# The second norm's mean taken out through the output weight, and a new order on three engines

**Profile.** The page is one execution under the profiler, slowest core; times in us unless marked ns, Lnnn a source line. Parts: engine busy times, 40 slices in busy tenths (PEclk is TensorE's granted clock), DMA queues, the critical chain, the costliest instruction groups (busy, mean ns, idle before and its releaser), DMA issues.

```text
span 160.0 us, 1975 instructions
## 1 busy us (share of the span) xinstructions
PE 134.7 (84%) x697; PEld 105.0 (66%) x697; DVE 126.2 (79%) x240; ACT 78.4 (49%) x148; POOL 22.4 (14%) x35
## 2 busy tenths in 40 slices
PE   7999979546999877999999999989999524695993
PEld 7867757434769755777777766876777323594781
DVE  0307789999859999379999998899468996999943
ACT  3012421971327428474068600855669869872600
POOL 3000000000000000000000000000008989780000
PEclk9999999996899996899999999999999975559999
DMA  5999970000000000000000000000000000000004
GB/s 174 378 400 424 412 296 4 0 0 0 2 0 0 0 4 2 0 0 0 0 0 0 4 0 0 0 0 6 0 0 0 0 0 0 4 0 0 0 0 148
DMA packets 3176, 9.03 MB, mean 56 GB/s; under 512 B 480, under 2 KB 992, under 8 KB 2912
## 3 DMA queue, kind: packets, MB, share of 16 engines
q1 hardware_dynamic: 3024, 8.91, 14.4%
q10 hardware_dynamic: 144, 0.01, 0.1%
HBM read 8.34 MB, written 0.59 MB: 56 GB/s over the span
## 4 chain that ended last, share of the span: by engine, by line
DVE 39%; PE 36%; ACT 11%; POOL 7%; issue 6%; DVEq 0%; POOLq 0%; ACTq 0%
PE ps L1012 13%; PE ps L1261 4%; PE ps L1256 4%; PE ps L1021 4%; PE ps L1257 4%; PE ps L1107 3%; POOL arena L305 3%; PE ps L1104 3%; DVE mx L957 3%; DVE xk L652 2%; DVE ffn_raw L584 2%; DVE ffn_int L562 2%; DVE bmax L548 2%; DVE dm L646 2%; POOL arena L313 2%
## 5 line engine op out<-in xcount | busy, mean ns | idle before, releaser
L1104 PE MATMUL ps<-mean_w 128*128 128x128 f32 x144 | 22.0, 318 | 3.7 <-POOL arena L329 1.4
L1104 PEld LDWEIGHTS ps<-mean_w 128*128 128x128 f32 x144 | 21.1, 232 | 4.6 <-POOL arena L329 1.8
L305 POOL TENSOR_SCALAR arena<-arena,fac 128x576 int16<-128x576 f32 x5 | 5.9, 1182 | 118.3 <-DVE fac L880 118.3
L1012 PE MATMUL ps<-xk,wkey 128*128 128x288 f32 x64 | 18.5, 442 | 2.0 <-ACT front L424 2.0
L1012 PEld LDWEIGHTS ps<-xk,wkey 128*128 128x128 f32 x64 | 12.8, 204 | 6.7 <-ACT front L424 3.2
L1195 PE MATMUL ps<-front,wval 128*128 128x288 f32 x64 | 16.3, 408 | 0.3 <-DVE front L736 0.3
L499 ACT ACTIVATE arena<-ps,wrow 128x288 f32<-128x288 f32 x24 | 11.6, 499 | 6.6 <-PE ps L1261 6.6
L1195 PEld LDWEIGHTS ps<-front,wval 128*128 128x128 f32 x64 | 12.1, 190 | 4.0 <-DVE front L736 0.8
L1256 PE MATMUL ps<-x_hi,ffn_hi 128*128 128x288 f16 x48 | 12.8, 286 | 0.3 <-DVE x_hi L898 0.3
L1257 PE MATMUL ps<-x_hi,ffn_lo 128*128 128x288 f16 x48 | 12.7, 286 | 0.0
L1012 PE MATMUL ps<-xk,wk 128*128 128x288 f32 x16 | 6.0, 536 | 4.7 <-DVE xk L652 4.7
(11 more groups left out here) (161 smaller groups left out, 306.1 us busy)
## 6 DMA issues: line engine op xcount, KB each, us to landing
wkey<-wkey_dram SPq DMA_DIRECT2D x1, 1024.0 KB, 10.7
wval<-wval_dram SPq DMA_DIRECT2D x1, 1024.0 KB, 12.7
front<-patches_dram SPq DMA_DIRECT2D x3, 288.0 KB, 4.0
front<-patches_dram SPq DMA_DIRECT2D x1, 864.0 KB, 8.2
front<-wtok_dram SPq DMA_DIRECT2D x3, 256.0 KB, 3.3
ffn_raw<-wgate_dram SPq DMA_DIRECT2D x1, 768.0 KB, 6.5
ffn_raw<-wup_dram SPq DMA_DIRECT2D x1, 768.0 KB, 14.1
ffn_raw<-wdown_dram SPq DMA_DIRECT2D x1, 768.0 KB, 15.4
```

What stands on the lines that cost most here:

```text
L305: pool.tensor_scalar(dst[:, m, :], src[:, m, :], fac[:, i:i + 1], 0.0, ALU.mult, ALU.add)\
L1012: last = pe.matmul(dst, w[:, k, m * P:(m + 1) * P], src[:, c, k, :], start=(k == 0), stop=(k == blocks - 1))
L1104: pe.matmul(ps[:, b, 0:P], mean_w[:, :], mean_w[:, :], start=True, stop=True)
```

**Timings so far.**

- Time, median of 3 runs: 161.26 us (161.25 to 161.71)
- The profiled execution: 161.82 us, span 160.0 us
- Busy share of the span: PE 84%, VectorE 79%, ScalarE 49%, GpSimd 14%
- Mean granted TensorE clock: 0.936 of full
- Matmul records / VectorE / ScalarE instructions: 697 / 240 / 148
- HBM traffic: 8.34 MB read, 0.59 MB written

**Reference program.**

```python
h = _L0_tok_ref(x, L0_tok_W, L0_tok_b)                  # patch embedding
h = h + _L0_attn_ref(_layernorm(h, axis=-1), ...)       # attention and gated block
h = h + _L0_ffn_ref(_layernorm(h, axis=-1), ...)        # quantised feed-forward
```

```python
        x = x + rwkv @ Wo.T
        h = layer_norm(x, ln2_w, ln2_b)
        hh = time_shift(h)
        xk = h * ffn_tmk + hh * (1 - ffn_tmk)
        xr = h * ffn_tmr + hh * (1 - ffn_tmr)
        kk = jnp.square(jax.nn.relu(xk @ Wkey.T))
        kv = kk @ Wval.T
        x = x + jax.nn.sigmoid(xr @ Wrec.T) * kv
```

**Change tried.** The mean of `x0 + rwkv @ Wo.T` over the features is the mean of the product alone, since `x0` has none. So the row sums of the output weight are taken once (`out_centre`), a weight with its row means subtracted replaces `wo`, and a second one, `wo_mean`, holds the row means in every column (`centre_out`, on ScalarE). `residual` then gives the deviation directly, into `dev`; `mean2`, `deviation(1, c)` and the fold for chunk 1's mean are gone. The mean itself, one number per token, is made by two matmuls per chunk with `wo_mean` (`out_means`), kept in `lnr` (`out_mean`), and added to `h` only ahead of the last output (`add_mean`); the third norm doesn't see a number that all features of a token share. `normalise(1, c)` writes `xv`, as `dev` is still needed for `hx`.

The lists of VectorE, ScalarE and TensorE are also put into a new order, of which the main moves are: `round_weights(0)` and `deviation(0, 1)` ahead of the first scan, chunk 1's first norm further ahead, `half_var(0, 0)` ahead of the second embedding, `receptance_head(1, .)` ahead of `value_head(1)`, `values(0, 0, 0, 4)` ahead of the last keys, the `quotient(1)` behind five relus, `rescale(2)` and `normalise(2, 0)` behind `channel_out(1)`. All eight hidden squares of chunk 0 and seven of chunk 1 stay on ScalarE.

```diff
-        OB, MEAN2, VAR2, RECB, KEYB, VALB = (4, 0), (6, 0), (7, 1), (4, 0), (2, 3), (6, 4)
+        OB, VAR2, RECB, KEYB, VALB = (4, 0), (7, 1), (4, 0), (2, 3), (6, 4)
         MEAN3, VAR3 = (6, 2), (7, 3)
-        MEAN, VAR = (MEAN1, MEAN2, MEAN3), (VAR1, VAR2, VAR3)
+        OMB = (6, 0)
+        MEAN, VAR = (MEAN1, None, MEAN3), (VAR1, VAR2, VAR3)
...
+            def centre_out():
+                act.wait_ge(wo_shift_ready, 1)
+                for k in range(FB):
+                    act.activation(wo_mean[:, k, :], mean_w[:, :], ACT.Copy, scale=wo_sum[:, k:k + 1])\
+                        .then_inc(wo_mean_ready, 1)
+                    act.activation(wo[:, k, :], wo[:, k, :], ACT.Identity, bias=wo_shift[:, k:k + 1])\
+                        .then_inc(wo_ready, 1)
+
+            def out_mean(c):
+                act.wait_ge(omean_done, c + 1)
+                act.activation(lnr[:, c, 1, :], bank(OMB[c]), ACT.Copy).then_inc(omean_ready, 1)
...
+            centre_out()
             key_out(0)
+            square(0, 1)
             value_out(0)
+            rstd(0, 1)
+            soft_abs(0, 0)
             exps01(0)
-            square(0, 1)
-            soft_abs(0, 0)
             gain_out(0)
             soft_exp(0, 0)
-            rstd(0, 1)
+            quotient(0)
+            key_out(1)
             soft_log(0, 0)
-            quotient(0)
+            soft_abs(0, 1)
             sigmoid_out(0, 0)
-            key_out(1)
+            soft_exp(0, 1)
+            square(1, 0)
             value_out(1)
-            square(1, 0)
-            soft_abs(0, 1)
             rstd(1, 0)
+            gain_out(1)
             exps01(1)
-            gain_out(1)
-            soft_exp(0, 1)
             soft_log(0, 1)
+            out_mean(0)
             sigmoid_out(0, 1)
+            soft_abs(1, 0)
             relu(0, 0)
+            relu(0, 1)
+            relu(0, 2)
+            square_hidden(0, 0)
+            square_hidden(0, 1)
+            relu(0, 3)
+            square_hidden(0, 2)
+            relu(0, 4)
+            square_hidden(0, 3)
             quotient(1)
-            for m in range(1, HK):
-                relu(0, m)
-                if m == 2:
-                    soft_abs(1, 0)
-                if m == 3:
-                    soft_exp(1, 0)
-                if m == 4:
-                    soft_log(1, 0)
-                if m - 1 < ACT_SQ[0]:
-                    square_hidden(0, m - 1)
-            if ACT_SQ[0] == HK:
-                square_hidden(0, HK - 1)
+            square_hidden(0, 4)
+            relu(0, 5)
+            relu(0, 6)
+            square_hidden(0, 5)
+            square_hidden(0, 6)
+            relu(0, 7)
+            square_hidden(0, 7)
             square(1, 1)
             rstd(1, 1)
+            out_mean(1)
+            soft_exp(1, 0)
+            soft_log(1, 0)
             sigmoid_out(1, 0)
+            relu(1, 0)
             soft_abs(1, 1)
-            relu(1, 0)
+            relu(1, 1)
+            square_hidden(1, 0)
+            relu(1, 2)
+            square_hidden(1, 1)
+            relu(1, 3)
             soft_exp(1, 1)
-            for m in range(1, HK):
-                relu(1, m)
-                if m == 1:
-                    soft_log(1, 1)
-                if m == 3:
-                    sigmoid_out(1, 1)
-                if m == 4:
-                    square(2, 0)
-                if m - 1 < ACT_SQ[1]:
-                    square_hidden(1, m - 1)
+            relu(1, 4)
+            soft_log(1, 1)
+            relu(1, 5)
+            square_hidden(1, 2)
+            square_hidden(1, 3)
+            relu(1, 6)
+            relu(1, 7)
+            square_hidden(1, 4)
+            square_hidden(1, 5)
+            square_hidden(1, 6)
+            sigmoid_out(1, 1)
+            square(2, 0)
+            weights_out(0, 1)
             rstd(2, 0)
...
             def round_weights(i):
                 w3 = ffn_raw[:, i, :].rearrange("p (n q) -> p n q", q=QB)
                 q3 = ffn_int[:, :].rearrange("p (n q) -> p n q", q=QB)
+                if i:
+                    dve.wait_ge(wq_ready, i)
...
-                dst = tmp if n == 0 else dev
+                dst = (tmp, xv, dev)[n]
...
+                if n == 1 and j == 1:
+                    dve.wait_ge(omean_done, c + 1)
...
-                    t = x0[:, c, b, :]
-                    dve.tensor_tensor(t, t, bank(OB[c] + b), ALU.add).then_inc(x1_ready, 1)
+                    last = dve.tensor_tensor(dev[:, c, b, :], x0[:, c, b, :], bank(OB[c] + b), ALU.add)
+                    if b == 0 and (1, c) in HALVED:
+                        last.then_inc(dev_half_ready, 1)
+                last.then_inc(dev_ready, 1)
...
             def hx(c):
-                dve.wait_ge(x1_ready, FB * (c + 1))
-                dve.tensor_tensor(cols(h, c), cols(h, c), cols(x0, c), ALU.add).then_inc(hx_ready, 1)
+                dve.wait_ge(dev_ready, CH + c + 1)
+                dve.tensor_tensor(cols(h, c), cols(h, c), cols(dev, c), ALU.add).then_inc(hx_ready, 1)
+
+            def out_centre():
+                dve.wait_ge(dma["in_wo"], 16)
+                dve.tensor_reduce(wo_sum[:, :], wo[:, :, :], AX.X, ALU.add).then_inc(wo_sum_ready, 1)
+                dve.wait_ge(wo_sum_ready, 1)
+                dve.tensor_scalar(wo_shift[:, :], wo_sum[:, :], -1.0 / D, None, ALU.mult).then_inc(wo_shift_ready, 1)
+
+            def add_mean(c):
+                dve.wait_ge(h2_ready, FB * (c + 1))
+                dve.wait_ge(omean_ready, c + 1)
+                dve.tensor_tensor(cols(h, c), cols(h, c), twice(lnr[:, c, 1, :]), ALU.add).then_inc(h3_ready, 1)
...
             block_maxima(0)
+            out_centre()
             block_scales(0)
-            dve.wait_ge(const_ready, 9)
             normalise(0, 0)
+            outer_norm(0)
             affine(0, 0)
             shift(0, 0)
             mix(0, 0, 0)
             mix(0, 0, 1)
             mix(0, 0, 2)
-            outer_norm(0)
+            round_weights(0)
+            deviation(0, 1)
             maxima(0)
             first_maxima(0)
-            deviation(0, 1)
+            bonus_exponents(0)
             exponents(0)
-            bonus_exponents(0)
-            row_scales(0)
+            normalise(0, 1)
+            affine(0, 1)
             arrival(0)
+            shift(0, 1)
             weight_state(0)
+            mix(0, 1, 0)
+            denominator(0)
+            mix(0, 1, 1)
+            mix(0, 1, 2)
             value_state(0)
-            normalise(0, 1)
-            denominator(0)
-            affine(0, 1)
-            shift(0, 1)
             logsig(0, 0)
-            mix(0, 1, 0)
             numerator(0)
-            mix(0, 1, 1)
             scaled(0)
             rwkv(0)
-            mix(0, 1, 2)
             maxima(1)
+            first_maxima(1)
             residual(0)
-            deviation(1, 0)
-            first_maxima(1)
+            bonus_exponents(1)
             exponents(1)
-            bonus_exponents(1)
             normalise(1, 0)
             affine(1, 0)
             shift(1, 0)
             mix(1, 0, 0)
+            logsig(0, 1)
             mix(1, 0, 1)
-            logsig(0, 1)
+            outer_norm(1)
+            weight_state(1)
             arrival(1)
-            weight_state(1)
             value_state(1)
             denominator(1)
+            row_scales(0)
             numerator(1)
             scaled(1)
             rwkv(1)
-            outer_norm(1)
-            hx(0)
+            block_maxima(1)
             residual(1)
-            fold_tokens(1, 1)
-            round_weights(0)
-            deviation(1, 1)
-            hx(1)
+            block_scales(1)
             fold_squares(1, 1)
             rescale(0)
-            logsig(1, 0)
             normalise(1, 1)
             affine(1, 1)
             shift(1, 1)
             mix(1, 1, 0)
             mix(1, 1, 1)
-            block_maxima(1)
+            hx(0)
+            logsig(1, 0)
+            round_weights(1)
+            row_scales(1)
             channel_out(0)
-            fold_tokens(2, 0)
-            block_scales(1)
-            round_weights(1)
+            block_maxima(2)
+            block_scales(2)
+            fold_tokens(0)
             logsig(1, 1)
             deviation(2, 0)
-            row_scales(1)
+            square_relu(1, 7)
+            row_scales(2)
+            hx(1)
             rescale(1)
+            round_weights(2)
             fold_squares(2, 0)
-            block_maxima(2)
-            block_scales(2)
-            round_weights(2)
-            for m in range(ACT_SQ[1], HK):
-                square_relu(1, m)
+            channel_out(1)
+            rescale(2)
+            deviation(2, 1)
             normalise(2, 0)
-            dve.wait_ge(norm_ready, 2 * CH + 1)
-            dve.tensor_reduce(mx[:, 0, 0:1], cols(dev, 0), AX.XY, ALU.max, apply_absolute_value=True)\
-                .then_inc(mx_ready, 1)
-            row_scales(2)
```

(115 more changed lines are left out.)

48 lines of the change are left out of this document (29 added, 19 removed).

**Effect.** Change in run time: -3.7%.

The changed kernel takes **155.71 us** (median of 4 executions, 155.32 to 158.24) against 161.49 for the kernel before in the same comparison (161.25 to 161.83): a ratio of 0.963, interval 0.960 to 0.967. The forecast was 157.8, with a range from 155.8: faster, as forecast, but by 5.8 us in place of 3.5, just outside the range.

The account below looks back on a forecast made before the run. VectorE was taken to bound 20 to 44 us, waits between engines 54 to 71 us. Terms -0.3 + 1.4 - 2.2 - 3.9 + 1.5 = -3.5 us gave 157.8 from a median of 161.26, range 155.8 to 160.4.

Parts of the forecast that it names:

- the clock between the chunks: TensorE ahead of chunk 1's key product: 2.9 us of idle, then half clock under that product, +1.4 (bounds 0 and 1.7).
- the clock stays up: Rival: TensorE keeps full clock after the 2.9 us of idle between the chunks; -4.9, 156.4 us, chance 0.27.
- Keys and values: Gated block's products: 44.3 us become 40.5 with no wait above 0.2, -3.9, half of it the idle of 1.97.
- First scan: VectorE's front: rounding and a deviation ahead of the scan start it at 25.4 in place of 23.98, +1.4.
- the slower rival: VectorE work behind arrival(0) waits for exps01(0), which hangs on a chain over three engines; some 162 us, chance 0.07.
- The output product: End of chunk 0's first part: starts at 42.75 for 43.19 at full clock; residual's second half then gives -0.3.
- The second norm: Chunk 0, ahead of the gated block: shorter norm starts the first gated product at 51.5 for 54.03, another -2.2.
- The end of the stage: Last value to last local maximum's end: 8.2 us of VectorE work, before 6.65, with rescale(2) moved there; +1.5.
- The tail: Two additions of 0.68 inside VectorE's 1.83 us wait for the last products: cost nothing, without that cover 1.4.
- The rival of ScalarE or VectorE pacing the keys: Gated block: ScalarE delays over 0.3 stop TensorE, half the 3.9 is lost; 159.8 us, chance 0.16.

Follow-up runs that it names:

- r_again: The changed kernel run again without any change: 158.41, 158.96, 158.17 and 155.61 us, a median of 158.29.
- e_warm: 22 warming matmuls in place of 12 ahead of chunk 1's key product, against the changed kernel: 156.33 us, ratio 0.970 to the kernel before.

**Why the prediction was wrong.**

**The step that failed is the clock between the chunks**: half clock was taken as likeliest after an idle of 2.9 us, at +1.4. The idle was forecast well (2.81), but by their spans 8 of 12 executions kept the clock (one of the eight and two of the four others were traced). The rival "the clock stays up" is what came out, at 155.3 to 155.9 for its 156.4. The argument had three rows of idle, 3.81 and 1.97 us with half clock behind them and 1.73 without, and placed 2.9 by its length alone; here one length is followed by either clock, so the chance of the kept clock was set too low.

**Its price was mis-sized as well**: +1.4 forecast, 2.7 measured (spans 156.4 and 153.7; 2.6 without the two ends). One product at half speed was counted, with 3.85 us and 0.3 of room; two were, the first took 4.18 and put 1.93 of wait into VectorE's list, and the second holds `sigmoid_out(0, 0)` behind `soft_abs(0, 1)`.

**Keys and values were mis-sized the other way**: -3.9 forecast. From the gated block's first product to the last value it was 44.3; it is 39.1 (51.52 to 82.72 + 7.92), so **-5.2**. The list was right and no wait appeared; the unit was wrong. 0.25 per record came from 4.53 / 18, which holds the last record's full length; between starts 32 records take 82.24 - 74.48 = 7.76, 0.2425 each, where the list has 8.1. And the list as printed (three times 2.0, four times 8.1, and 2.5) adds up to 40.9 us, not 40.5: added rightly the term would have been -3.4, and further off. Nor was the loss of the kernel before only the idle of 1.97 and the half clock behind it. Its chunk 1 also lost time in short waits, here under keys and values:

```profile
80.73 4.04 PE L1012 MATMUL ps<-xk,wkey 128*128 128x288 f32 x16
85.09 4.43 PE L1012 MATMUL ps<-xk,wkey 128*128 128x288 f32 x16
89.84 3.56 PE L1195 MATMUL ps<-front,wval 128*128 128x288 f32 x14
```

At full clock the second 16 records of keys take 0.39 more than the first, and the 14 of values 3.89 to the next start (93.73 in the earlier trace rows) for 3.40 at 0.2425 each. The new order has no such wait.

The two sizes nearly cancel where the clock is lost (158.3 forecast for the profiled execution, counted from 161.82; 158.24 measured): that agreement is luck. Where the clock is kept, the choice alone would have given 156.4, inside the range; it is the second size that took the time just below it (-4.9 forecast with the clock kept, -6.3 between the profiles, 161.82 to 155.48). And which kind the median of four falls on is chance as far as these runs show: in `r_again` it is 158.29, close to the forecast, with the same two sizes wrong.

**What was right.** First scan 25.33 and 25.14 for 25.4. `arrival(0)` without a wait in its row, so the slower rival had no place. The output product at 42.87 for 42.75 with the clock up. The second norm: first gated product 51.52 for 51.5, 2.51 earlier than 54.03. The end of the stage 8.0 (90.64 to 98.64) for 8.2, though not for the reason given: with `rescale(2)` gone it stays as long, since chunk 0's reciprocal root, made behind the last values, is then waited for. The tail: 1.83 of wait became 1.42 of additions and 0.52. The rival of ScalarE or VectorE pacing the keys is excluded by TensorE's 38.98 busy of 39.0 (its 160 records make 38.8 us at 0.2425 each).

**Where the gain comes from.** The kernel before has the two kinds too: in 2 of its 43 executions beside these runs the mean clock is 0.956, as in the usual execution of the changed one, and their spans are 156.3 and 156.4. Three more with 0.946 have 157.5 to 157.6, between these and the usual ones with 0.925 to 0.936. Against the two, 153.7 to 154.0 is only 2.5 us better. So more than half of the 5.8 us between the medians seem to be stretches at half clock and the waits that hang on them, which the new order mostly no longer has. That is a comparison of executions, of which the two at 0.956 were not traced, and not an experiment that sets the clock.

**What to carry to other kernels.**

An idle of TensorE of two to three microseconds should be priced as a chance of half clock with everything queued behind the slow products; with the idle filled by matmuls over data that is there anyway, no execution was of the longer kind. Price a long product by the distance between starts of its records, not by a group's length over its count. Taking steps out of a chain is worth what the order on the other queues lets it be: here the removal alone gave 0.5 us in its trace, with another product in front of the variance. And where times of one kernel differ by 2 us, compare traces between two marks inside the span, outside of which the change does nothing.

**What was not expected of the hardware.**

The same idle of 2.81 us is followed by a granted clock of 1.00 or of 0.50, in the same program; a cause was not found. In the feed-forward part the clock falls to half in every trace, and where it does so is worth 0 to 2.0 us at the end (55.0 and 57.0 us from the last maximum on).

In the profiles of the kernels that hold both parts of the change VectorE idles 0.5 us ahead of `rwkv(0)` with itself as the releaser (0.52 in the row at 41.97), although its own instruction ahead had begun 1.28 earlier and lasts 0.76; in the kernel before and in the two with one part alone it doesn't. Left open.

With ten more narrow warming matmuls (20 records) the time outside the span is 1.84 to 2.94 in `e_warm`, up to 1.1 above the 1.8 of most executions of the changed kernel; with six wide ones it is 1.76 to 1.83. Why was not tried.
